# A sandwich layer of attention and mixture of experts: the spread of the expert weights with 128 instead of 64 rows of operands

## The chip, the cores and the metric

The kernel runs on the 8 cores of one Trainium2 chip. Each core computes one batch of 512 tokens, and no data passes between cores. The metric is the device time of the slowest core in microseconds, the median of several executions. Before the change it is 193.37 us (three runs, 193.34 to 193.6).

## The reference

The input is `x` of 8 batches x 512 tokens x 128 features, in float32. The layer has two parts, each of the form `x = x + layernorm(f(layernorm(x)))`:

```python
# part 1: attention, 16 heads of 8, with relative positions
scores = (einsum(Q, K) + einsum(Q, rel_table[clip(i - j + 127, 0, 254)])) / sqrt(8)
out = softmax(scores) @ V, then @ Wo.T + bo
# part 2: 32 experts of width 64, and one shared expert of width 128
scores = softmax(xf @ gw + gb)             # over the 32 experts
keep   = the 4 of 8 groups whose two best scores have the largest sum
cw     = the scores of the 4 best experts inside the kept groups, 0 elsewhere
y      = sum over e of cw[:, e] * ((silu(xf @ w1[e] + b1[e]) * (xf @ w3[e] + b3[e])) @ w2[e] + b2[e])
y     += silu(xf @ sw1 + sb1) * (xf @ sw3 + sb3) @ sw2 + sb2
```

Every expert is computed for every token, and the weight `cw` (zero for most) multiplies the hidden values.

## The kernel before

Each engine has its own program, and the order of its instructions is written out by hand; semaphores connect them. The attention part runs over 64 tiles of 8 queries (line 1058 to 1090), then comes the expert part, and this is where the change lies.

The 512 tokens are worked in two halves of 256. The experts are taken in pairs, since two of them fill 128 hidden features: 16 blocks of routed experts and one block for the shared expert, 17 per half, 34 in all, counted by `m` from 0 to 33. In the first half block 0 is the shared expert, in the second half the shared expert is the last, block 33. For each `m` TensorE's program does three things:

- `expert_in(m)` (lines 1134 to 1136): six matmuls of 128 rows and 256 columns in float16, three for each of the two inputs of the block (the weights are split in a high and a low part). It waits until the PSUM bank is free, which is when VectorE has made the hidden values of the block that had the bank before. The first half has four banks, the second three.
- `expert_out(m - 4)` (line 1165): two float32 matmuls, each of them run as two passes, that add the block's share to the output; it waits for that block's hidden values. The first one of each half is preceded by a one-row bias product (line 1158), the fifth by 32-row products for the experts' output bias (line 1163).
- `expert_weights(m)` (line 1148), the spread, for routed blocks only, 32 in all: a matmul that copies the weight of expert `e` and token `t` to the 64 rows of hidden features that belong to the expert. Its stationary operand is a slice of the selection matrix `bc_sel`; its moving operand is `cwT_hl`, which holds the transposed weights in rows 0 to 63 (a high part in 32 rows and a low part in 32). It waits until ScalarE has moved the spread of two blocks earlier (two PSUM banks).

The rest of a block's way is: ScalarE applies silu (line 914) and copies the spread from PSUM to SBUF (line 924); GpSimd multiplies the two (line 470, `weighted_silu`); VectorE adds the bias to the second input and multiplies (line 745, `hidden`). Only then may the bank be used again.

Between the blocks of the first half the second half is prepared. TensorE projects its attention output after block 2, transposes its normalised rows after block 8 (line 964, tile `normed`), computes the gate logits after block 9 (with a one-row bias product, line 970), and transposes the gate weights in block 16 (line 1118). VectorE computes the norms (the last step is line 520) and the selection of the experts (lines 677 to 727) in the same queue as the `hidden` products: ten steps after that of block 9 (`GATE_ALSO`), three after each of the following ones. ScalarE makes the gate's exponentials (line 904) after block 9, for which it loads another function table. `weightsT(1)` on VectorE (lines 732 and 733) writes the second half's weights to `cwT_hl` and `cwT`, and the spread of block 17 waits for it.

`bc_sel` is filled in all its 128 rows (line 620): row p of it is one where p modulo 32 is the expert. `cwT_hl` has 128 rows too; the kernel before writes and reads only its first 64. A one-row or 32-row or 64-row product is one whose operands lie on so many partitions.

Of the kernel before, what the change touches and what calls it, by code (L numbers as in the profile page):

```python
# [42 lines left out]
HN = HT * P  # L43
# [65 lines left out]
def program(nc, x, Wq, bq, Wk, bk, Wv, bv, Wo, bo, rel, gw, gb, w1, b1, w3, b3, w2, b2,  # L109
            sw1, sb1, sw3, sb3, sw2, sb2, out):  # L110
    ctx = ExitStack()
    with ctx:
        def sb(name, shape, dt=F32):
            return ctx.enter_context(nc.sbuf_tensor(name, shape, dt))

        def sem(name):
            return ctx.enter_context(nc.semaphore(name))
# [10 lines left out]
        bc_sel = sb("bc_sel", [P, EXPERTS, INTER], F16)  # L128
# [57 lines left out]
        cwT_hl = sb("cwT_hl", [P, SEQ], F16)  # L186
# [25 lines left out]
        A13, C, CW, YE = [S[1], S[2], S[0], O], [T[0], T[2]], [T[2], Y], [T[1], O]  # L212
        CW_HI, CW_ROWS = 2 * EXPERTS, 3 * EXPERTS
# [71 lines left out]
        s_c = sem("expert_weights_spread")  # L285
# [15 lines left out]
        def spread_blocks(m):  # L301

            return min(m, HALVES * BLOCKS)

        def block_of(m):

            n, k = m // NB, m % NB
            return n, (k if n == 0 else (k + 1) % NB)
# [9 lines left out]
        def half(n):  # L318
            return slice(n * HN, (n + 1) * HN)
# [167 lines left out]
        def _(dve):  # L487
            V = nc.vector
# [51 lines left out]

            everything = slice(0, NT)
            V.memset(to_phase[:, :], 0.0)
            core = slice(LINE_CORE, LINE_CORE + REL)
            dve.wait_ge(s_x, 16)
            for _ in statistics(0, x_in[:, :, :], everything):
# [413 lines left out]
        def _(pe):  # L959
            M = pe.matmul  # L960
# [44 lines left out]
            for c in range(COLG):  # L1005
                M(QB[c][0:STACK, :], wq_st[:, c, :, :].rearrange("p s n -> p (s n)"), xnT[:, :],  # L1006
                  start=True, stop=True).then_inc(s_q, 1)
# [131 lines left out]
            def expert_weights(m):  # L1139

                n, k = block_of(m)
                if k == 0:
                    return
                if k == 1:
                    pe.wait_ge(s_cwt, n + 1)
                if spread_blocks(m) > 2:
                    pe.wait_ge(s_cc, spread_blocks(m) - 2)
                M(C[spread_blocks(m) % 2][:, 0:HN], bc_sel[0:CW_HI, 2 * k - 2:2 * k, :].rearrange("p e f -> p (e f)"),  # L1148
                  cwT_hl[0:CW_HI, half(n)], start=True, stop=True).then_inc(s_c, 1)

            def expert_out(m):
                n, k = block_of(m)
# [61 lines left out]
            for m in range(HALVES * NB + LAG_Y):  # L1214
                if m < HALVES * NB:
                    if m >= EARLY:
                        expert_in(m)
                    if m == BY["weightsT"]:
                        weightsT(1)
                if m >= LAG_Y:  # L1220
                    expert_out(m - LAG_Y)
                if m < HALVES * NB:
                    expert_weights(m)
                if m == BY["project"]:
                    project(1)
                if m == BY["normedT"]:
                    second_normedT(1)
                if m == BY["logits"]:
                    logits(1)
# [25 lines left out]
```

## Time and profile before

| what | value |
|---|---|
| time, median of 3 runs | 193.37 us (193.6, 193.37, 193.34) |
| span of the profiled execution, slowest core (core 1) | 191.6 us (190.2 to 191.6 over the cores) |
| difference of the median and that span | 1.8 us |
| TensorE busy | 176.4 us, 92% |
| VectorE busy | 131.2 us, 68% |
| ScalarE busy | 118.0 us, 62% |
| GpSimd busy | 74.3 us, 39% |

For the profiled execution only the span is on the page (from the first to the last instruction); the runs' times contain also what lies around it. TensorE's busy time is the time with a matmul in flight: single matmuls of 128 or 256 columns last some 0.27 us but follow one another every 0.11 us. So its cost is read from the distances of the starts. The granted clock of TensorE is 0.97 to 0.98 of full speed as a mean over the span on every core, and 1.00 in all windows from 130 to 180 us.

### The profile page before, as it was taken

To read this page: it belongs to the slowest core of one execution; us is meant where nothing else is said; L and a number is where in the kernel's file an instruction comes from. 1 tells how busy PE (TensorE), PEld (TensorE's weight loads), DVE (VectorE), ACT (ScalarE), POOL (GpSimd) and SP (SyncE) were. 2 spreads that over 40 slices of the span, in tenths; PEclk is the share of its full clock that TensorE was granted. 3 is DMA by queue.
4 is the path that set the end of the run, shared out by engine and by line. 5 is a ranking of instruction groups with operands and counts; after the bars stand their busy time and mean duration, and the time that the engine had idled before them with its cause. 6 is when DMAs were issued, how large, how long until landed. Compare 5 with 4: busy or idle time off the path is not lost.

```text
span 191.6 us, 5011 instructions; the slowest of 8 cores (190.2 to 191.6 us)
## 1 busy us (share of the span) xinstructions
PE 176.4 (92%) x1976; PEld 118.5 (62%) x1976; DVE 131.2 (68%) x317; ACT 118.0 (62%) x280; POOL 74.3 (39%) x79
## 2 busy tenths in 40 slices
PE   3799837999999999999999999999999889999990
PEld 2653332555575776666766667676777668778780
DVE  2927997976577896774667995985583895335334
ACT  3326695767676866785667996743457944446630
POOL 4701499937798039000000200001563443354531
PEclk9999995799999999999999999999999999999997
DMA  2134950000000540000000000000000000000000
GB/s 57 31 85 93 230 150 3 0 5 0 3 0 0 151 88 0 3 0 5 3 3 0 0 3 3 2 3 3 0 3 3 0 0 2 3 0 27 0 3 27
DMA packets 5437, 4.79 MB, mean 25 GB/s; under 512 B 601, under 2 KB 4894, under 8 KB 5414
## 3 DMA queue, kind: packets, MB, share of 16 engines
q1 hardware_dynamic: 5324, 4.46, 9.5%
q8 instruction: 16, 0.26, 0.5%
q14 instruction: 7, 0.06, 0.1%
q10 hardware_dynamic: 90, 0.01, 0.0%
HBM read 4.19 MB, written 0.28 MB: 23 GB/s over the span
## 4 chain that ended last, share of the span: by engine, by line
PE 79%; DVE 12%; issue 3%; ACT 2%; DMA 2%; POOL 1%; POOLq 0%; DVEq 0%; ACTq 0%
PE T L964 15%; PE S L1063 11%; PE O L1090 10%; PE S L1058 10%; PE S L1134 4%; PE O L1165 3%; PE T L1165 3%; DVE qp L609 3%; PE O L1029 3%; PE T L1148 3%; PE S L1135 3%; PE S L1136 3%; PE S L1006 2%; DVE k_stack L586 2%; DMA x_in<-in_L_attn_x 2%
## 5 line engine op out<-in xcount | busy, mean ns | idle before, releaser
L876 ACT ACTIVATE probs<-S,neg_max 128x512 f32<-128x512 f32 x64 | 44.0, 688 | 26.6 <-DVE neg_max L625 26.2
L625 DVE TENSOR_REDUCE neg_max<-S 128x1 f32<-128x512 f32 x64 | 43.7, 687 | 22.3 <-PE S L1063 21.7
L470 POOL TENSOR_TENSOR act<-act,probsT 128x256 f32<-128x256 f32 x32 | 23.2, 727 | 48.7 <-ACT probsT L924 48.7
L964 PE MATMUL T<-ident,probs 128*128 128x128 f32 x256 | 39.4, 278 | 0.0
L964 PEld LDWEIGHTS T<-ident,probs 128*128 128x128 f32 x256 | 30.6, 144 | 2.1 <-issue 0.4
L1058 PE MATMUL S<-k_stack,qc 96*32 96x160 f16 (+32 forms) x512 | 26.9, 286 | 4.0 <-DVE qp L609 4.0
L745 DVE SCALAR_TENSOR_TENSOR h_sb<-S,late_cols,act 128x256 f32<-128x256 f32 x30 | 14.3, 482 | 21.2 <-POOL act L470 17.7
L1063 PE MATMUL S<-toep,qp 128*128 128x136 f16 (+31 forms) x128 | 25.9, 286 | 0.0
L1090 PE MATMUL O<-probsT,v_pad 128*32 128x128 f32 x512 | 21.7, 280 | 0.0
L914 ACT ACTIVATE act<-S,late_cols 128x256 f32<-128x256 f32 x30 | 14.3, 475 | 10.8 <-PE S L1136 10.6
L632 DVE COPY probsT<-T 128x512 f32<-128x512 f32 x30 | 20.4, 678 | 0.4 <-PE T L964 0.4
L884 ACT ACTIVATE probsT<-T 128x512 f32<-128x512 f32 x34 | 20.1, 591 | 0.4 <-PE T L964 0.4
L409 POOL TENSOR_TENSOR stats<-stats,mhalf 128x2 f32<-128x2 f32 (+1 forms) x7 | 5.2, 742 | 38.0 <-DVE stats L514 37.9
L1058 PEld LDWEIGHTS S<-k_stack,qc 96*32 96x32 f16 x512 | 11.2, 98 | 11.9 <-issue 9.4
L924 ACT ACTIVATE probsT<-T 128x256 f32<-128x256 f32 x32 | 12.3, 385 | 9.6 <-PE T L1148 9.6
L1134 PE MATMUL S<-x_hl,w_hi 128*128 128x256 f16 x60 | 16.6, 277 | 1.1 <-DVE h_sb L745 1.1
L1135 PE MATMUL S<-x_hl,w_hi 128*128 128x256 f16 x60 | 16.4, 273 | 0.0
L1136 PE MATMUL S<-x_hl,w_lo 128*128 128x256 f16 x60 | 16.4, 273 | 0.0
L1063 PEld LDWEIGHTS S<-toep,qp 128*128 128x128 f16 x128 | 7.3, 98 | 14.5 <-issue 14.5
L1090 PEld LDWEIGHTS O<-probsT,v_pad 128*32 128x32 f32 x512 | 11.7, 109 | 6.5 <-issue 6.3
L424 POOL TENSOR_TENSOR qc<-q_stack,groupmask 96x512 f16<-96x512 f16 x12 | 14.0, 1196 | 0.0
L433 POOL TENSOR_TENSOR qp<-q_rows,phase 128x2048 f16<-128x2048 f16 x3 | 11.0, 3661 | 5.7 <-ACT q_rows L856 5.7
(184 smaller groups left out, 268.2 us busy)
## 6 DMA issues: line engine op xcount, KB each, us to landing
x_in<-in_L_attn_x SPq DMA_DIRECT2D x1, 256.0 KB, 3.1
out_dram<-xn SPq DMA_DIRECT2D x2, 128.0 KB, 1.9
toep<-embedding_lines_dram SPq DMA_DIRECT2D x2, 126.0 KB
w<-in_L_ffn_sw SPq DMA_DIRECT2D x2, 64.0 KB, 2.6
probsT<-in_L_attn_Wq SPq DMA_DIRECT2D x1, 64.0 KB, 1.9
probsT<-in_L_attn_Wk SPq DMA_DIRECT2D x1, 64.0 KB, 2.0
probsT<-in_L_attn_Wv SPq DMA_DIRECT2D x1, 64.0 KB
probsT<-in_L_attn_Wo SPq DMA_DIRECT2D x1, 64.0 KB
```

The source lines that it names most:

```text
L470: pool.tensor_tensor(out=act1[:, a, :], in0=act1[:, a, :], in1=c_sb[:, n % NA13, :], op=ALU.mult).then_inc(s_g, 1)
L625: V.tensor_reduce(neg_max[:, t:t + 1], S[t % NS][:, :], AX, ALU.max, negate=True).then_inc(s_m, 1)
L632: V.tensor_copy(probsT[:, g % 2, :, at:at + QT], T[t % NS][:, :].rearrange("p (n i) -> p n i", i=QT)).then_inc(s_tv, 1)
L876: A.activation(probs[:, t % NE, :], S[t % NS][:, :], ACT.Exp, bias=neg_max[:, t:t + 1], accum_out=sums[:, t:t + 1]).then_inc(s_e, 1)
L884: A.activation(probsT[:, g % 2, :, at:at + QT], T[t % NS][:, :].rearrange("p (n i) -> p n i", i=QT), ACT.Copy).then_inc(s_ta, 1)
L964: last = pe.transpose(bank[:, t * P:(t + 1) * P], src[:, t, :], ident[:, :])
L1058: M(bank[c * ROWS:(c + 1) * ROWS, lo:hi], qc[:, c, t, :, :].rearrange("p h i -> p (h i)"), k_stack[:, c, side, lo:hi], start=first, stop=F ...
L1063: last = M(bank[:, left:right], qp[:, t, :, :].rearrange("p h i -> p (h i)"), toep[:, k, at + left:at + right], start=False, stop=(k == 1))
L1090: last = M(O[c * ROWS:(c + 1) * ROWS, g * P:(g + 1) * P], v_pad[:, j * COLG + c, h * ROWS:(h + 1) * ROWS], probsT[:, g % 2, j * HEADS + c ...
L1134: M(bank, w13_hi[:, w, k, :], x2_hl[:, 0, at], start=True, stop=False)
L1135: M(bank, w13_hi[:, w, k, :], x2_hl[:, 1, at], start=False, stop=False)
L1136: last = M(bank, w13_lo[:, w, k, :], x2_hl[:, 0, at], start=False, stop=True)
```

## The change

The matmul of `expert_weights` takes all 128 rows of both operands. For this the tile `cwT_hl` is set to zero once, at the start of VectorE's program, in all rows; rows 64 to 127 stay zero from then on, so the rows of `bc_sel` behind 64 are multiplied by zero. Nothing else changes: not the columns, not the waits, not the order.

```diff
@@ VectorE's program, at its start
             V.memset(to_phase[:, :], 0.0)
+            V.memset(cwT_hl[:, :], 0.0)
             core = slice(LINE_CORE, LINE_CORE + REL)
             dve.wait_ge(s_x, 16)
@@ TensorE's program, expert_weights(m)
-                M(C[spread_blocks(m) % 2][:, 0:HN], bc_sel[0:CW_HI, 2 * k - 2:2 * k, :].rearrange("p e f -> p (e f)"),
-                  cwT_hl[0:CW_HI, half(n)], start=True, stop=True).then_inc(s_c, 1)
+                M(C[spread_blocks(m) % 2][:, 0:HN], bc_sel[:, 2 * k - 2:2 * k, :].rearrange("p e f -> p (e f)"),
+                  cwT_hl[:, half(n)], start=True, stop=True).then_inc(s_c, 1)
```

## Rows read from the trace of the kernel before

**Rows 1.** The page: its first line, and busy time by engine.
```profile
span 191.6 us, 5011 instructions; the slowest of 8 cores (190.2 to 191.6 us)
...
PE 176.4 (92%) x1976; PEld 118.5 (62%) x1976; DVE 131.2 (68%) x317; ACT 118.0 (62%) x280; POOL 74.3 (39%) x79
```

**Rows 2.** The page's chain that ended last, shares of the span by engine.
```profile
PE 79%; DVE 12%; issue 3%; ACT 2%; DMA 2%; POOL 1%; POOLq 0%; DVEq 0%; ACTq 0%
```

**Rows 3.** Groups of weight loads: busy us, mean ns, idle before.
```profile
L1134 PEld LDWEIGHTS S<-x_hl,w_hi 128*128 128x128 f16 x60 | 5.9, 98 | 5.1 <-DVE h_sb L745 1.4 <-issue 0.4
...
L1148 PEld LDWEIGHTS T<-cwT_hl,bc_sel 64*128 64x128 f16 x32 | 3.0, 93 | 4.1 <-issue 0.6
```

**Rows 4.** Timeline of TensorE's matmuls, block 12: start, duration, line (some lines merge several).
```profile
149.86 0.28 PE L1134 MATMUL S<-x_hl,w_hi 128*128 128x256 f16 x1
...
150.52 0.61 PE L1165 MATMUL T<-w_sb,h_sb 128*128 128x128 f32 x4
...
150.63 0.50 PE L1165 MATMUL T<-w_sb,h_sb 128*128 128x128 f32 x3
...
151.06 0.28 PE L1148 MATMUL T<-cwT_hl,bc_sel 64*128 64x256 f16 x1
151.28 0.28 PE L1134 MATMUL S<-x_hl,w_hi 128*128 128x256 f16 x1
```

**Rows 5.** Timeline of TensorE's weight loads in the same stretch.
```profile
150.41 0.53 PEld L1165 LDWEIGHTS T<-w_sb,h_sb 128*128 128x128 f32 x4
151.06 0.09 PEld L1148 LDWEIGHTS T<-cwT_hl,bc_sel 64*128 64x128 f16 x1
151.27 0.10 PEld L1134 LDWEIGHTS S<-x_hl,w_hi 128*128 128x128 f16 x1
```

**Rows 6.** Timeline of the matmuls behind block 8's spread.
```profile
144.31 0.28 PE L1148 MATMUL T<-cwT_hl,bc_sel 64*128 64x256 f16 x1
144.52 0.44 PE L964 MATMUL Y<-ident,normed 128*128 128x128 f32 x2
144.79 0.27 PE L1134 MATMUL S<-x_hl,w_hi 128*128 128x256 f16 x1
```

**Rows 7.** Timeline of the matmuls, blocks 14 to 32, four of them.
```profile
153.44 0.28 PE L1134 MATMUL S<-x_hl,w_hi 128*128 128x256 f16 x1 [0.67 <-DVE h_sb L745]
...
157.87 0.43 PE L1118 MATMUL Y<-ident,cwx 128*96 128x128 f32 x2 [0.30 <-DVE cwx L727]
...
160.10 0.28 PE L1148 MATMUL T<-cwT_hl,bc_sel 64*128 64x256 f16 x1
...
183.43 0.28 PE L1148 MATMUL T<-cwT_hl,bc_sel 64*128 64x256 f16 x1
```

**Rows 8.** Timeline of VectorE: last norm step, a step of the selection, weights written.
```profile
142.65 1.00 DVE L520 TENSOR_SCALAR normed<-x,stats 128x128 f32<-128x128 f32 x2 [0.32 <-POOL stats L409]
...
150.91 1.39 DVE L688 SCALAR_TENSOR_TENSOR gt<-gt,gs 128x8 f32<-128x8 f32 x2
...
159.34 0.42 DVE L733 COPY cwT<-Y 32x256 f32<-32x256 f32 x1
```

**Rows 9.** Timelines of ScalarE, GpSimd and VectorE: the gate's table load; the last products.
```profile
146.71 1.28 ACT L904 ACT_TABLE_LOAD   x1
...
184.28 0.73 POOL L470 TENSOR_TENSOR act<-act,probsT 128x256 f32<-128x256 f32 x1 [0.69 <-ACT probsT L924]
...
185.04 0.92 DVE L745 SCALAR_TENSOR_TENSOR h_sb<-S,late_cols,act 128x256 f32<-128x256 f32 x2 [0.94 <-POOL act L470]
```

**Rows 10.** VectorE's start; TensorE at 29.84; busy and granted clock (1.00 full), 32 to 36.
```profile
0.98 0.48 DVE L542 MEMSET to_phase<- 128x512 uint32 x1 [0.98 <-PEq L1243]
3.95 0.87 DVE L509 BATCH_NORM_STATS2 six<-x_in 128x6 f32<-128x128 f32 x4 [2.48 <-DMA x_in<-in_L_attn_x]
...
29.84 0.62 PE L1058 MATMUL S<-k_stack,qc 96*32 96x136 f16 x8 [3.98 <-DVE qp L609]
...
32.00:36.00 4.00, 4.00 (x34) 2.22 (x30) 3.88 (x8) 2.88 (x9) 4.00 (x5) 0.51 0.00 0
```

## The prediction

> **What bounds the kernel now.** The page comes first: the profiled execution has a span of 191.6 us, and TensorE is busy for 92% of it [rows 1]. The chain of waits says whether that busy time also sets the end: 79% of it is TensorE, 12% VectorE [rows 2]. So a TensorE nanosecond is worth a nanosecond, except where the chain leaves the engine. The changed instruction, the spread (line 1148), runs 32 times, all in the expert stage; its weight load takes 93 ns, that of a 128-row neighbour 98 ns [rows 3]. Durations of single instructions don't tell what they cost on a pipelined engine; the distances between starts do.
>
> The timeline of one expert block shows them [rows 4]. The block starts at 149.86 with six matmuls of 256 columns; the next group starts at 150.52, so 0.66 / 6 = 0.11 us each. The four passes of the two output matmuls start at 150.52, 150.63 and so on, again 0.11 apart, so a fifth instruction in the same stream would start at 150.52 + 4 x 0.11 = 150.96. The spread starts at 151.06, that is 0.10 late. It has 256 columns as the six have, so the next block should start 0.11 later, at 151.17; it starts at 151.28, again 0.11 late. The block takes 151.28 - 149.86 = 1.42 us, and 0.21 us of it is gaps at the two edges of the spread.
>
> The weight loads say where the gaps come from [rows 5]. The loads of the output matmuls begin at 150.41, 0.11 us before their first matmul: loaded ahead, while others stream. The load of the spread begins at 151.06, together with its matmul, and the load of the next 128-row matmul at 151.27, 0.01 us before it (151.28). Nothing is loaded ahead where the row count changes. Is it the rows, or the semaphore wait that stands ahead of both instructions? The output matmuls wait for a semaphore too and start with no gap [rows 4]. The place behind the eighth spread decides [rows 6]: from spread to transposes (64 to 128 rows) 144.52 - 144.31 = 0.21; from the transposes to the same line 1134 with its same wait there is none: the two passes take 0.44 together, one takes 0.28 [rows 4], so the second starts 0.16 after the first, at 144.68, and line 1134 follows at 144.79, the bare 0.11. The gap goes with the change of rows and not with the wait.
>
> The Trainium skill, TensorEngine Tiling, section Key Properties, says that changing the tiling mode drains the engine; 64 rows against 128 is such a change, and the 0.10 and 0.11 us agree. Against this edit stands a sentence of TensorE: Matmul & The Clock Gate, Part 3, The mechanism: weight loads overlap with matmuls in flight only where the row groups differ. By it a 128-row spread couldn't load ahead among 128-row matmuls either, the gaps would stay, and the sum would be 0 (a rival below). The load at 150.41 contradicts it.
>
> **The change part by part.**
> (a) The spread's operands have 128 rows. Its load goes from 93 to 98 ns at the row of its neighbour, and is now issued ahead; the matmul still streams 256 columns, 0.11. Both gaps go where the neighbours have 128 rows: 0.21 per spread. Two spreads (the second and the ninth) are followed by a one-row bias product, where a change of rows stays: 0.10 each. Bounds: no gap goes (0), or all go (30 x 0.21 + 2 x 0.10 = 6.5 us). I take that they go, by the stream of 128-row loads and matmuls in [rows 4, 5]. How much reaches the end has to be worked out by stage.
>
> (b) Blocks 1 to 9, up to the second half's gate. Before the transposes at 144.52 stand eight spreads: one at 0.21, one at 0.10, five at 0.21, and the eighth, 0.21: 1.57 us. The transposes also need VectorE's normalised rows, ready at 142.65 + 1.00 = 143.65 [rows 8], 0.87 before they run. That chain hangs on blocks 4 to 6 and so moves too, by some 0.6 us (the gaps ahead of block 4's spread); ready at 143.05, the transposes can move by 1.45. I take 1.4. The ninth spread's entry gap gives 0.1 more, so that ScalarE's table load for the gate exponentials (146.71) [rows 9] moves by 1.5. Bounds: 0.9 (had the VectorE chain not moved at all) to 1.6.
>
> (c) Blocks 10 to 16. Here VectorE bounds. TensorE waits 0.67 us for it at 153.44 and 0.30 us at 157.87 [rows 7], since the selection of experts stands in VectorE's queue ahead of the products that free the buffers: one pair of its operations takes 1.39 us beside GpSimd's products [rows 8]. This chain starts from the exponentials and keeps its length, so the gaps that vanish in blocks 10 to 16 buy nothing; TensorE only waits longer, at 153.44 by about three spreads, 0.6 us more. What is late next is the seventeenth spread: its rows are ready when VectorE ends at 159.34 + 0.42 = 159.76, and with a hand-over of 0.06 (an estimate; VectorE starts 0.03 after GpSimd ends at 185.01 [rows 9]) it can start at 159.82 in place of 160.10 [rows 7, 8], 0.28 earlier. Through this spread: 1.5 + 0.3 = 1.8 us. Bounds: 0.4 more or less, half a GpSimd product's time falling inside the selection or outside.
>
> (d) Blocks 17 to 33. From the spread at 160.10 to the last at 183.43 [rows 7] TensorE never waits. The exit gap of the first, 0.11, and both gaps of the other 15 spreads: 0.11 + 15 x 0.21 = 3.26 us. Does a new bound come? With three buffers, block m+3 waits for the hidden values of block m. A block starts 1.20 before its spread [rows 4]; for the last spread, GpSimd's product starts 0.85 after it (184.28) and VectorE's at 185.04, and one takes 0.46 (two in 0.92) [rows 9]. So from a block's start to its hidden values 1.20 + 1.61 + 0.46 = 3.27 us, 3.17 without the entry gap. Three blocks of 1.42 - 0.21 = 1.21 are 3.63 us: 0.46 of room, less a hand-over of 0.06. GpSimd (0.73 a block) isn't the bound either. The first half's output steps on VectorE fall in here and may eat this room once: 0.1 lost.
>
> (e) The end. The last output matmuls need VectorE's product of the last block, ready at 185.04 + 0.92 = 185.96; TensorE reaches them sixteen passes and six matmuls after the spread's exit: 183.43 + 0.22 + 22 x 0.11 = 186.07. The last exit gap gives TensorE 0.11, but VectorE allows 0.05: 0.06 lost. The store behind it is unchanged.
>
> (f) The memset of the 128x512 float16 tile. It stands behind one of 128x512 words of 32 bits, twice the bytes, that takes 0.48 us from 0.98, and VectorE then idles 2.48 us until the input lands at 3.95 [rows 10]. At 0.24 by size, 0.48 at most, it is covered by that load. If the cover were gone it would cost at most 0.48.
>
> Sum: 1.5 + 0.3 + 3.26 - 0.1 - 0.06 = 4.9 us. The starts are rounded to 0.01; the first 128-row matmul after a spread also has a successor 0.01 further off, 0.15 in the second half. I take 5.0. Span 191.6 - 5.0 = 186.6. The page gives the span of the profiled execution; the median of the runs is 193.37, 1.8 us above, for what lies around the span. This part doesn't change: 193.37 - 5.0 = 188.4 us.
>
> **The rivals.**
> - All gaps reach the end: VectorE's selection moves fully with TensorE, as if (c) were no bound. For: TensorE is never idle in the second half. Against: the waits at 153.44 and 157.87. 6.5 us less: 186.9.
> - A new bound in the second half: the hand-overs between ScalarE, GpSimd and VectorE, or GpSimd products falling into the selection. If collisions use up the 0.4 of room, blocks take 1.30 in place of 1.21 and 15 x 0.09 = 1.4 is lost; with 0.5 more in (c) 3.1 remain: 190.3. For: the 1.39 us pair [rows 8]. Against: the regular distances after 160.10.
> - The edit doesn't do what it says: the gaps belong to this instruction's wait or operands and not to its rows. Sum 0, 193.4. For: every spread has a wait. Against: [rows 4 to 6]. The rule of the Trainium skill on row groups (TensorE: Matmul & The Clock Gate, Part 3) gives this result too.
> - Slower: TensorE's clock falls in the selection stretch. The trace shows such a fall once: after 3.98 us of idling before 29.84 the granted clock is 0.51 from 32 to 36 us, the 1.2 GHz level [rows 10]. TensorE's wait at 153.44 grows from 0.67 to about 1.3 us. At the lower level a block of 11 streams of 0.11 takes twice as long, 1.2 us more, so the fall would cost 1 us for every 2 us it lasts; against a gain of 5.0 it makes the kernel slower once it lasts over 10 us. 12 us of it give 194.4. Against: 1.3 us is a third of that idle time.
>
> **How the numbers follow.** The forecast, with a gain from 4.2 to 5.8, gets 0.66; all gaps reaching the end 0.10; a new bound, gain 1 to 4.2, 0.15; no effect 0.05; slower 0.04. The range 187.0 to 189.9 takes in the bounds of (b) and (c) and the larger part of the neighbouring cases. A run can tell 0.2% (0.4 us) from no change. Faster by more than that: 0.66 + 0.10 + 0.15 = 0.91; within it 0.05; slower 0.04.
>
> **What would show it.** (a): the spread's load starts 0.1 us or more ahead of its matmul, and starts go 0.11 / 0.11 at its edges; blocks after the seventeenth spread 1.20 to 1.21 us apart. (b): the table load of the gate exponentials near 145.2. (c): TensorE's longest wait before the fourteenth block grows to 1 us or more, the seventeenth spread near 158.3. (e): the last spread near 180.1 to 180.2. (f): VectorE's first statistics still at 3.95. The forecast is wrong if the load still begins with its matmul, if blocks take over 1.25 us, or if the granted clock of the expert stage isn't 1.00.

## The result, and the profile after

The changed kernel takes 188.53 us (median of 4 runs, 188.38 to 188.65), the kernel before 193.47 us in the same comparison (193.34 to 193.6). The ratio is 0.9743, with a 95% interval of 0.9731 to 0.9755: 4.94 us faster, against 5.0 forecast. The span of the profiled execution went from 191.6 to 186.9 us, with core 3 the slowest in place of core 1; this is 4.7 us, as block 1 starts 0.2 us later on the core of the second profile (below). Line numbers behind line 543 are one higher now: the spread is line 1149, the six matmuls of a block 1135 to 1137, the output matmuls 1166, the transposes 965, `hidden` 746.

The page of the kernel after, its first line, the busy times and the chain's shares by engine; they answer to [rows 1, 2].

```profile
span 186.9 us, 5012 instructions; the slowest of 8 cores (185.9 to 186.9 us)
...
PE 170.7 (91%) x1976; PEld 118.7 (63%) x1976; DVE 133.0 (71%) x318; ACT 117.3 (63%) x280; POOL 74.4 (40%) x79
...
PE 74%; DVE 18%; issue 3%; DMA 2%; ACT 2%; POOLq 0%; POOL 0%; DVEq 0%; ACTq 0%
```

TensorE has as many matmuls as before and 5.7 us less busy time, though its weight loads take 0.2 us more. What went is distance between instructions, not their duration. VectorE's share of the chain rose from 12% to 18%.

One block of the kernel after, block 11, first the matmuls and then the weight loads; it answers to [rows 4, 5]. Columns: start, duration, engine, line.

```profile
146.72 0.27 PE L1135 MATMUL O<-x_hl,w_hi 128*128 128x256 f16 x1
...
147.37 0.61 PE L1166 MATMUL T<-w_sb,h_sb 128*128 128x128 f32 x4
147.82 0.27 PE L1149 MATMUL T<-cwT_hl,bc_sel 128*128 128x256 f16 x1
147.93 0.27 PE L1135 MATMUL S<-x_hl,w_hi 128*128 128x256 f16 x1
```

```profile
147.71 0.10 PEld L1149 LDWEIGHTS T<-cwT_hl,bc_sel 128*128 128x128 f16 x1
147.82 0.10 PEld L1135 LDWEIGHTS S<-x_hl,w_hi 128*128 128x128 f16 x1
```

The load of the spread begins at 147.71, 0.11 us before its matmul (147.82), and the next block's load 0.11 before its own. The output matmuls start at 147.37, so the spread follows after 0.45 us, the four passes at 0.11 each, with no gap, and the next block 0.11 us behind it. The block takes 147.93 - 146.72 = 1.21 us, before 1.42.

The further matmuls of the kernel after that mark the stages; they answer to [rows 6, 7].

```profile
131.50 0.28 PE L1135 MATMUL S<-x_hl,w_hi 128*128 128x256 f16 x1
...
143.15 0.38 PE L965 MATMUL Y<-ident,normed 128*128 128x128 f32 x2
...
151.91 0.28 PE L1135 MATMUL S<-x_hl,w_hi 128*128 128x256 f16 x1 [1.18 <-DVE h_sb L746]
...
156.50 0.42 PE L1119 MATMUL Y<-ident,cwx 128*96 128x128 f32 x2 [0.33 <-DVE cwx L728]
...
158.44 0.28 PE L1149 MATMUL T<-cwT_hl,bc_sel 128*128 128x256 f16 x1
...
178.65 0.27 PE L1149 MATMUL T<-cwT_hl,bc_sel 128*128 128x256 f16 x1
...
179.42 2.53 PE L1166 MATMUL O<-w_sb,h_sb 128*128 128x128 f32 x20
```

The two profiled cores reach block 1 at slightly different times: at 131.30 before, as the next line shows, and at 131.50 after. Within the one profiled execution of the kernel after, the cores reach it anywhere from 130.62 to 131.50, so this is no effect of the change, and the stages are compared from there.

The same block of the kernel before.

```profile
131.30 0.28 PE L1134 MATMUL S<-x_hl,w_hi 128*128 128x256 f16 x1
...
184.31 2.42 PE L1165 MATMUL O<-w_sb,h_sb 128*128 128x128 f32 x20
```

| event, us after block 1's first matmul | before | after | moved |
|---|---|---|---|
| transposes behind block 8 | 13.22 | 11.65 | 1.57 |
| block 14, after the wait for VectorE | 22.14 | 20.41 | 1.73 |
| spread of block 17 | 28.80 | 26.94 | 1.86 |
| last spread (block 32) | 52.13 | 47.15 | 4.98 |
| end of the last output matmuls | 55.43 | 50.45 | 4.98 |
| end of the span | 60.3 | 55.4 | 4.9 |

Read downwards: 1.57 us up to the transposes, only 0.29 more from there to the spread of block 17, where VectorE's selection bounds, and 3.12 over the fifteen blocks behind it. TensorE's wait ahead of block 14 grew from 0.67 to 1.18 us, and the spread of block 12 waits some 0.2 us, as the next lines show: it starts 149.24 - 148.58 = 0.66 us behind the start of the output passes in place of 0.45. These two waits are where the gaps of blocks 10 to 13 went.

```profile
148.58 0.61 PE L1166 MATMUL T<-w_sb,h_sb 128*128 128x128 f32 x4
149.24 0.28 PE L1149 MATMUL T<-cwT_hl,bc_sel 128*128 128x256 f16 x1
```

VectorE and ScalarE in the kernel after; they answer to [rows 8, 9, 10].

```profile
1.47 0.27 DVE L543 MEMSET cwT_hl<- 128x256 uint32 x1
3.81 0.87 DVE L509 BATCH_NORM_STATS2 six<-x_in 128x6 f32<-128x128 f32 x4 [2.07 <-DMA x_in<-in_L_attn_x]
...
141.86 1.00 DVE L520 TENSOR_SCALAR normed<-x,stats 128x128 f32<-128x128 f32 x2 [0.37 <-POOL stats L409]
...
145.19 1.28 ACT L905 ACT_TABLE_LOAD   x1
...
157.96 0.42 DVE L734 COPY cwT<-Y 32x256 f32<-32x256 f32 x1
...
180.25 0.88 DVE L746 SCALAR_TENSOR_TENSOR h_sb<-S,late_cols,act 128x256 f32<-128x256 f32 x2 [0.73 <-POOL act L470]
```

### The profile page after: what moved, and what is told of

The parts are those of the page before. It is cut to its first block, busy times and chain, and to the rows that moved or that the text cites. A ratio compares the mean times of both kernels' runs of the same rounds, so it can differ in the third digit from the quotient of the medians.

```text
span 186.9 us, 5012 instructions; the slowest of 8 cores (185.9 to 186.9 us)
## 1 busy us (share of the span) xinstructions
PE 170.7 (91%) x1976; PEld 118.7 (63%) x1976; DVE 133.0 (71%) x318; ACT 117.3 (63%) x280; POOL 74.4 (40%) x79
## 4 chain that ended last, share of the span: by engine, by line
PE 74%; DVE 18%; issue 3%; DMA 2%; ACT 2%; POOLq 0%; POOL 0%; DVEq 0%; ACTq 0%
PE T L965 15%; PE S L1064 11%; PE S L1059 10%; PE O L1091 9%; PE O L1166 3%; DVE qp L610 3%; PE O L1030 3%; PE T L1166 3%; PE S L1135 3%; PE S L1137 3%; PE S L1136 3%; DVE k_stack L587 2%; PE S L1007 2%; DVE bc_sel L621 2%; DMA x_in<-in_L_attn_x 2%
## 5 line engine op out<-in xcount | busy, mean ns | idle before, releaser
L965 PE MATMUL T<-ident,probs 128*128 128x128 f32 x256 | 40.0, 280 | 0.4 <-DVE probsT L633 0.4
```

The lines of the kernel that those rows point to most:

```text
L965: last = pe.transpose(bank[:, t * P:(t + 1) * P], src[:, t, :], ident[:, :])
```

## The experiments

The kernels below share their runs of the kernel before: the first four have 193.49 us for it, the last three 193.40 us. All are the changed kernel with one expression or one part edited.

**Where the gain comes from.** In three kernels the number of rows depends on the block:

```diff
-                M(C[...][:, 0:HN], bc_sel[:, 2 * k - 2:2 * k, :]..., cwT_hl[:, half(n)], ...)
+                to = P if m < NB else CW_HI          # first_half
+                to = P if m >= NB else CW_HI         # second_half
+                to = P if 10 <= m < NB else CW_HI    # blocks_10_16
+                M(C[...][:, 0:HN], bc_sel[0:to, 2 * k - 2:2 * k, :]..., cwT_hl[0:to, half(n)], ...)
```

> The spread takes 128 rows in the first half's 16 blocks and 64 in the second half's. My theory (a gap of about 0.10 us at each change of the row count, and VectorE's selection of the experts bounds blocks 10 to 16): the gain up to block 17's spread, 1.6 to 1.9 us, is all there is, so about 191.7. The rival that all gaps of TensorE reach the end: 14 x 0.21 + 2 x 0.10 = 3.1 us, 190.3.

Measured: 191.73 us, ratio 0.9916 (0.9896 to 0.9935), 1.76 us faster by the medians. The rival's 190.3 is out by 1.4 us.

> The spread takes 128 rows in the second half's 16 blocks and 64 in the first half's. My theory: nothing but TensorE bounds these blocks, so 16 x 0.21 = 3.3 us less 0.1 to 0.2 that VectorE holds back at both ends: about 190.2, with blocks 1.21 us apart in place of 1.42. The rival that a new bound takes part of it there (GpSimd and the three buffers): 1.9 us, 191.5.

Measured: 190.39 us, ratio 0.9840 (0.9819 to 0.9861), 3.1 us faster. The gain lies at the lower end of the 3.1 to 3.2 us expected (the 190.2 was reckoned from 193.37, this comparison from 193.49) and well off the rival's 1.9. In its trace the spreads of blocks 18, 19 and 20 start at 159.68, 160.89 and 162.10, 1.21 apart as expected. The two halves bring 1.76 + 3.10 = 4.86 us together, the whole change 4.94: the parts add up within the noise.

> The spread takes 128 rows in blocks 10 to 16 alone, 64 elsewhere. My theory (VectorE's selection is the bound there): TensorE's wait before block 14 grows from 0.67 to about 1.3 us and only the gap behind the last wait, at block 16, can reach the end: 0.1 to 0.3 us, so 193.2. The rival that TensorE's gaps count everywhere: 7 x 0.21 = 1.5 us, 191.9.

Measured: 193.51 us, ratio 1.000 (0.9987 to 1.0013). Seven spreads have lost both of their gaps and nothing of it arrives; the rival's 191.9 is excluded. My own 193.2 is 0.3 too low, just outside the interval (193.24 to 193.74). The trace shows why. TensorE in that kernel, and VectorE's selection in the same kernel:

```profile
151.91 0.27 PE L1150 MATMUL T<-cwT_hl,bc_sel 128*128 128x256 f16 x1
153.37 0.28 PE L1135 MATMUL S<-x_hl,w_hi 128*128 128x256 f16 x1 [1.18 <-DVE h_sb L746]
...
159.97 0.28 PE L1150 MATMUL T<-cwT_hl,bc_sel 64*128 64x256 f16 x1
```

```profile
147.16 0.22 DVE L671 TENSOR_REDUCE gs<-Y 128x2 f32<-128x64 f32 x1 [0.50 <-PE Y L974]
...
153.23 0.41 DVE L717 TENSOR_TENSOR gt<-gate,gt 128x64 f32<-128x64 f32 x1
...
155.16 0.92 DVE L689 SCALAR_TENSOR_TENSOR gt<-gt,gs 128x32 f32<-128x32 f32 x2
156.12 0.23 DVE L692 TENSOR_TENSOR gt<-gt 128x64 f32<-128x64 f32 x1
...
157.68 0.22 DVE L728 SCALAR_TENSOR_TENSOR cwx<-cwx,cw_hi 128x64 f32<-128x64 f32 x1
```

The same five of VectorE's steps in the kernel before:

```profile
147.23 0.22 DVE L670 TENSOR_REDUCE gs<-Y 128x2 f32<-128x64 f32 x1 [0.50 <-PE Y L973]
...
153.30 0.21 DVE L716 TENSOR_TENSOR gt<-gate,gt 128x64 f32<-128x64 f32 x1
...
155.12 0.41 DVE L688 SCALAR_TENSOR_TENSOR gt<-gt,gs 128x32 f32<-128x32 f32 x2
155.57 0.72 DVE L691 TENSOR_TENSOR gt<-gt 128x64 f32<-128x64 f32 x1
...
157.60 0.21 DVE L727 SCALAR_TENSOR_TENSOR cwx<-cwx,cw_hi 128x64 f32<-128x64 f32 x1
```

From the logits' maximum to the last step of the gate weights the selection takes 157.68 - 147.16 = 10.52 us, in the kernel before 157.60 - 147.23 = 10.37: 0.15 us longer, with the same operations. Both kernels are level up to the step of line 717, 6.07 us behind the maximum; it takes 0.41 us in place of 0.21. The pair of line 689 looks worse, 0.92 in place of 0.41, but the step behind it takes 0.23 in place of 0.72, so there the long time only moved from one step to the next. All cores agree: the selection takes 10.37 to 10.39 us on every core of the kernel before and of `second_half`, and 10.51 to 10.54 on every core of this kernel, of `first_half` and of the changed kernel. TensorE is earlier in blocks 10 to 13 and so are GpSimd's products; other steps of the selection fall beside them now. So the faster TensorE loses a little on VectorE, and from the 0.21 us of block 16's spread 0.06 remain: with the first spread at 131.99 in this kernel and 132.06 before, the seventeenth comes 27.98 against 28.04 us later. That the earlier TensorE goes with the longer selection is shown; that GpSimd's products cause it is argued from their coincidence, and wasn't tried alone.

**What makes the gap.** Two kernels give the spread another number of rows.

```diff
+                to = 3 * EXPERTS      # rows96
+                to = EXPERTS          # rows32, leaves the low part of the weights out
```

> The spread takes 96 rows (rows 64 to 95 zero) in all blocks. Theory that the array has only few row modes and 96 rows run in the mode of 128: as with 128 rows, 188.5, loads ahead of their matmuls. Rival that every change of the row count costs the gap: as with 64 rows, 193.4.

Measured: 188.53 us, ratio 0.9742 (0.9725 to 0.9759), the same as with 128 rows. So it isn't that the row count must be equal: 96 rows run beside 128 with no gap. In its trace a spread starts at 147.99, 0.45 us behind its output passes (147.54), and the next block at 148.10, 0.11 behind the spread.

> The spread takes 32 rows, only the high part of the weights; the low part is left out of the result. Theory that a row mode below 128 costs one gap at each edge whatever its size: as with 64 rows, 193.4. Rival that the cost grows with the rows that are missing: gaps above 0.10 us, 32 x 0.05 = 1.6 us more, 195.

Measured: 193.63 us, ratio 1.0013 (1.0002 to 1.0024). The rival's 195 is excluded; the gaps cost what those of 64 rows cost. The remaining 0.2 us lie on VectorE: from the first spread to the seventeenth it is 28.30 to 28.31 us on every core, 28.02 to 28.04 before, and from there to the last 23.31 against 23.33. The selection takes 11.03 us in place of 10.37. Its trace holds one more answer, at the second spread, which has a one-row product behind it. Matmuls and loads of the kernel with 32 rows:

```profile
133.08 0.28 PE L1150 MATMUL T<-cwT_hl,bc_sel 32*128 32x256 f16 x1
133.20 0.59 PE L971 MATMUL Y<-rows 1*128 1x256 f32 x2
...
133.08 0.31 PEld L971 LDWEIGHTS Y<-rows 1*128 1x128 f32 x2
```

The same place in the kernel before:

```profile
133.04 0.28 PE L1148 MATMUL T<-cwT_hl,bc_sel 64*128 64x256 f16 x1
133.25 0.69 PE L970 MATMUL Y<-rows 1*128 1x256 f32 x2
```

From 32 rows to one row the next matmul comes 0.12 us later and its load is issued ahead, beside the spread; from 64 rows to one it comes after 0.21 us. So the rows fall into classes as far as tried here: 1 and 32 together, 64 alone, 96 and 128 together, and a gap of about 0.10 us stands where the class changes. This fits the Trainium skill, TensorEngine Tiling (Array Packing), section Tiling Modes, which lists configurations of 32, 64 and 128 rows.

**The memset.**

```diff
             V.memset(cwT_hl[:, :], 0.0)               # kept
+                to = CW_HI                            # the spread as before
```

> Only the memset of the changed kernel, the spread with 64 rows as before. Theory: covered by the load of the input, 193.4 to 193.5. Rival that it delays VectorE's first statistics: 0.27 us, 193.7.

Measured: 193.48 us, ratio 1.0005 (0.9996 to 1.0014), so at most 0.27 us. That is just where the rival's 0.27 lies, so the traces decide: in the kernel after, the memset takes 0.27 us at 1.47 and VectorE still idles 2.07 us for the input; in this kernel it idles 2.94 us for it. The cover holds.

**Further in the same direction.** If a change of the row class costs, the small bias products pay it as well.

```diff
-                    M(..., ones_row, bias.unsqueeze(1).to_broadcast([1, nt, n]), ...)
+                    M(..., ones_all, bias.unsqueeze(1).to_broadcast([P, nt, n]), ...)   # one in row 0, else zero
-                        M(YE[n][:, at], cwT[CW_HI:CW_ROWS, ...], b2_sb[CW_HI:CW_ROWS, :], ...)
+                        M(YE[n][:, at], cwT[:, ...], b2_sb, ...)
+            V.memset(rows[:, 0:3, :], 0.0).then_inc(s_zero, 1)
+            V.memset(cwT[:, :], 0.0)
+            sp.wait_ge(s_zero, 1)          # ahead of the loads of the biases
```

> On top of the change: the one-row bias products (lines 971 and 1159) and the 32-row products of the experts' output bias (line 1164) take 128 rows too, with zero rows added; three more tiles are cleared at the start, and the loads of the biases wait for that. Theory: each of the 12 places has two edges at 0.10 us, 2.4 us in all, of which those in the first half are held back by VectorE's norms; some 1.8 of it reaches the end, 186.7. Rival that it is the float32 two-pass form and not the rows that costs here, or that the memsets cost as much as they bring: 188.5.

Measured: 186.28 us, ratio 0.9635 (0.9622 to 0.9648), 7.1 us below the kernel before and 2.25 below the changed kernel. This is the fastest version found. The direction was right and the size too small. There are ten such places in the program and not twelve (two are in the attention part), and each costs more than two edges. The one-row product of block 4 in the kernel after, and then with 128 rows:

```profile
135.61 0.27 PE L1137 MATMUL S<-x_hl,w_lo 128*128 128x256 f16 x1
135.81 0.69 PE L1159 MATMUL T<-rows 1*128 1x256 f32 x2
136.44 0.71 PE L1166 MATMUL T<-w_sb,h_sb 128*128 128x128 f32 x4
136.99 0.27 PE L1149 MATMUL T<-cwT_hl,bc_sel 128*128 128x256 f16 x1
```

```profile
134.75 0.27 PE L1143 MATMUL S<-x_hl,w_lo 128*128 128x256 f16 x1
134.86 0.60 PE L1165 MATMUL T<-rows 128*128 128x256 f32 x2
135.29 0.61 PE L1172 MATMUL T<-w_sb,h_sb 128*128 128x128 f32 x4
135.74 0.27 PE L1155 MATMUL T<-cwT_hl,bc_sel 128*128 128x256 f16 x1
```

From the matmul ahead of it to the spread behind it, 136.99 - 135.61 = 1.38 us became 135.74 - 134.75 = 0.99: 0.39 us for one place. Entering the one-row product costs 0.20 - 0.11 = 0.09; its two passes and the exit 0.63 - 0.43 = 0.20; and the four passes behind it, of 128 rows themselves, still take 0.55 - 0.45 = 0.10 more. The other places of the expert part, measured in the same way, give 0.38 (the product behind the second spread), 0.39 for each of the 32-row ones (two of them in 1.77 - 1.00 = 0.77 us) and 0.33 (the gate logits). Ten places at these prices would be some 3.7 us. Of that 2.25 arrive: counted from block 1, the spread of block 17 comes 0.58 us earlier, though the five places ahead of it are worth 1.87; the second half gives 1.14 of its 1.16. Two waits of this kernel show where the rest stays:

```profile
142.04 0.44 PE L971 MATMUL Y<-ident,normed 128*128 128x128 f32 x2 [0.74 <-DVE normed L524]
...
148.19 0.28 PE L1155 MATMUL T<-cwT_hl,bc_sel 128*128 128x256 f16 x1 [0.39 <-ACT probsT L931]
```

The transposes behind block 8 now wait 0.74 us for VectorE's norms, which they reached with no wait in the kernel after. Up to there VectorE is the bound of the first half, and from block 10 on its selection is.

## Why the prediction was right, and where it was off

- **The gaps belong to the rows (a).** Shown. Loads go ahead, starts lie 0.11 apart at both edges, the spread's load takes 0.10 us. The second and ninth spreads kept their exit gap to the one-row products, as said. The rule of the Trainium skill that loads overlap only across different row groups (TensorE: Matmul & The Clock Gate, Part 3) did not hold: 128-row loads go ahead among 128-row matmuls in both traces.
- **Up to the gate (b), taken at 1.4 plus 0.1.** The transposes moved by 1.57 and ScalarE's table load by 1.72. The term was 0.2 too small: I had let VectorE's norms move by 0.6 us and bound the transposes. They moved by 0.99 (ready 12.35 us after block 1 before, 11.36 now), so TensorE got its full eight gaps. The product of block 4 did move by 0.63, but the last norm steps stand behind the product of block 5, which moved by 0.78, and the step of line 514 there took 0.17 us in place of 0.37.
- **The selection as a bound (c).** Shown by the kernel with 128 rows in blocks 10 to 16 alone, which gains nothing, and by the wait of 1.18 us. The 0.3 us more at the seventeenth spread were only 0.14 (1.86 less 1.72), since the selection became longer by some 0.15; that it "keeps its length" was wrong. The errors of (b) and (c) cancel, which is luck: 1.86 against 1.8. I had 1.3 us for the wait; the spread of block 12 had itself waited 0.2 for ScalarE to clear its bank (149.24), a wait that I had not named and that was covered.
- **The second half (d).** Fifteen blocks gave 3.12 us against 15 x 0.21 = 3.15. The room of 0.4 us in the ring of three buffers held, and the 0.1 us that I had set aside for VectorE's output steps was not lost. One of these steps does take 1.13 us there, with no effect on the distances of 1.21. The 0.15 us that I counted on top for the wider successor of each spread didn't come either: it is already in the block of 1.42.
- **The end (e).** From the last spread to the end of the last output matmuls it is 3.30 us in both traces: the whole last exit gap of 0.11 is lost, not 0.06. TensorE arrives earlier and its 20 passes take 2.53 in place of 2.42 us. VectorE's last product did come 0.05 earlier behind the last spread (2.48 us, 2.53 before), as reckoned; why the end doesn't follow it stays open. The mark set for the last spread, 180.1 to 180.2, contradicts the prediction's own sum: it takes only the 3.26 of (d) off 183.43 and leaves out the 1.8 ahead of it. With both it is about 178.4; measured 178.65, with block 1 starting 0.2 later.
- **The memset (f).** Hidden; 0.27 us where I had 0.24.
- **The rivals.** A new bound in the second half, the full gain of 6.5 us, and no effect are excluded by the runs above. The slower case, a fall of TensorE's clock during the longer wait, did not come: the granted clock from 142 to 158 us is 1.00, in a stretch in which TensorE is busy for 13.78 of 16 us.

The kernel after, window from 142 to 158 us: length, busy us of PE, PEld, DVE, ACT, POOL, granted clock, DMA share, GB/s.

```profile
142.00:158.00 16.00, 13.78 (x112) 11.35 (x113) 13.10 (x47) 10.29 (x26) 6.20 (x9) 1.00 0.01 2
```

## What to carry to other kernels

Look at the starts of the weight loads, not at the durations: a load that starts together with its own matmul, in a stream where the others run 0.11 us ahead, marks a gap of 0.1 us on each side, and adding zero rows until the matmul has its neighbours' row class removes it. The price is the clearing of the rows once, which was covered here. Then ask stage by stage who the bound is: a gap that is taken out where TensorE will wait for another engine anyway brings nothing, as with the seven spreads of blocks 10 to 16.

## What the hardware showed beyond the expectation

- Row counts act by class: 96 rows beside 128 cost nothing, 1 row behind 32 costs nothing (0.12 us to the next start), and 64 is apart from both (0.21 us).
- A one-row float32 product of two passes and 256 columns costs 0.38 to 0.39 us more than one of 128 rows that does the same, nearly twice the two edges of a float16 one; part of it (0.10) lies in the 128-row passes behind it. The same four-pass group with 128-row neighbours takes 0.45 us, here 0.55.
- A faster TensorE in blocks 10 to 16 goes with a selection on VectorE that is longer by 0.15 us, with the same operations in it, on every core.
